# Softplus by ScalarE's own function in both state-space layers, with table loads placed by hand

### Which function is being tuned?

```python
u = silu(conv(in_proj_w @ hidden) + conv_b)
dt_lo, Bm, Cm = split(x_proj_w @ u)
delta = jax.nn.softplus(dt_proj_w @ dt_lo + dt_proj_b)
A = -exp(A_log)
def step(state, xs):                      # 256 positions, 16 states a channel
    dA = jnp.exp(d_t[..., None] * A)
    state = state * dA + (d_t * u_t)[..., None] * B_t[:, None, :]
    return state, einsum('ben,bn->be', state, C_t)
y = (ys + D * u) * silu(z)
```

### What was edited?

Softplus is one ScalarE activation with the function Softplus, from PSUM straight into delta, in both layers. The Abs, Exp, Ln, Relu and Identity passes, VectorE's and GpSimd's correction steps and the additions that formed delta are gone. All table loads are placed by hand: exp set at the start, softplus set behind layer 0's convolution tanh, exp set behind softplus, softplus and exp set again behind layer 0's loop, silu set ahead of the last expert step, and the copy of the Hadamard matrix (hadr) moves there too. Layer 1's softplus moves from the middle of the loop (k = 6 and later) to behind it. The first two products with B in layer 0 are made by VectorE from PSUM, where it was one before, and ScalarE's copy of that first pair is left out; the counts in the waits follow from that.

```diff
             def bmul(ly, k):
-                pool.wait_ge(sm("Bs_ready"), NPAIR * ly + m + 1)
+                pool.wait_ge(sm("Bs_ready"), NPAIR * ly + m)
...
-            def log1p_rest1(part):
-                if part == 0:
-                    pool.wait_ge(sm("plus1_ready"), 1)
-                    plus1 = s_ln.rearrange("p h t -> p (h t)").rearrange("p (k t) -> p k t", t=P)
-                    link(pool.tensor_tensor(plus1, plus1, ones[:].unsqueeze(1).broadcast_to([P, NH * L // P, P]), ALU.subtract))
-                if part == 1:
-                    link(pool.tensor_tensor(s_abs, s_exp, s_ln, ALU.subtract))
-                if part == 2:
-                    pool.wait_ge(sm("relu_ready1"), 1)
-                    pool.tensor_tensor(s_relu, s_abs, s_relu, ALU.add).then_inc(sm("rest1_ready"), 1)
-            for k in range(1, DS):
+            for k in range(2, DS):
                 bmul(0, k)
-                if k in (11, 13, 14):
-                    log1p_rest1((11, 13, 14).index(k))
...
-            def softplus_abs(ly):
+            def tables(name):
+                nc.scalar.preload_act_table_set(name)
+
+            def softplus(ly):
                 act_e.wait_ge(sm(f"pre_done{ly}"), 1)
-                A(s_abs, z_of(ly), ACT.Abs).then_inc(sm(f"abs_ready{ly}"), 1)
-                act_e.wait_ge(sm(f"abs_ready{ly}"), 1)
-                A(s_exp, s_abs, ACT.Exp, scale=-1.0).then_inc(sm(f"exp_ready{ly}"), 1)
-                act_e.wait_ge(sm(f"exp_ready{ly}"), 1)
-            def softplus_rest1():
-                A(s_relu, z_of(1), ACT.Relu).then_inc(sm("relu_ready1"), 1)
-                A(s_ln, s_exp, ACT.Identity, bias=1.0).then_inc(sm("plus1_ready"), 1)
-            def softplus_ln(ly):
-                A(s_ln, s_exp, ACT.Ln, bias=1.0).then_inc(sm(f"ln_ready{ly}"), 1)
+                A(delta[ly], z_of(ly), ACT.Softplus).then_inc(sm(f"delta_ready{ly}"), 1)
             def copy_B0(m):
                 act_e.wait_ge(sm("bb_ready"), m + 1)
-                if m == 0:
-                    act_e.wait_ge(sm("bmul_first"), 1)
-                if m >= 2:
-                    act_e.wait_ge(sm("bmul_done"), 2 * (m - 1) - 1)
+                if m >= 3:
+                    act_e.wait_ge(sm("bmul_done"), 2 * (m - 2))
...
+            tables("exp_and_others")
             act_e.wait_ge(sm("ld_a"), 16)
...
             conv_tanh(0)
+            tables("softplus")
...
             take_proj(0)
-            softplus_abs(0)
-            softplus_ln(0)
-            act_e.wait_ge(sm("ln_ready0"), 1)
-            A(scrap[:], Aneg[:, 0, 0, 0:1], ACT.Exp)
             act_e.wait_ge(sm("zero_ready"), 1)
             for i in range(2):
                 clear_first(i)
+            softplus(0)
+            tables("exp_and_others")
             act_e.wait_ge(sm("delta_ready0"), 1)
             exp_dA(0, 0)
-            copy_B0(0)
             exp_dA(0, 1)
...
-                if k == 6:
-                    softplus_abs(1)
-                if k == 8:
-                    softplus_rest1()
...
-            act_e.wait_ge(sm("rest1_ready"), 1)
-            softplus_ln(1)
-            act_e.wait_ge(sm("ln_ready1"), 1)
-            A(scrap[:], Aneg[:, 0, 0, 0:1], ACT.Exp)
+            tables("softplus")
+            softplus(1)
+            tables("exp_and_others")
             sum_abs(0)
...
+                if s == STEPS - 2:
+                    tables("silu_and_others")
+                    act_e.wait_ge(sm("ld_had"), 16)
+                    A(hadr, had, ACT.Copy).then_inc(sm("hadr_ready"), 1)
...
-            A(scrap[:], Aneg[:, 0, 0, 0:1], ACT.Silu)
-            A(hadr, had, ACT.Copy).then_inc(sm("hadr_ready"), 1)
...
             def spread_B0(m):
-                if m >= 1:
-                    pe.wait_ge(sm("Bs_ready"), m)
+                if m == 1:
+                    pe.wait_ge(sm("bmul_first"), 2)
+                if m >= 2:
+                    pe.wait_ge(sm("Bs_ready"), m - 1)
...
             spread_B0(1)
-            pe.wait_ge(sm("relu_ready0"), 1)
+            pe.wait_ge(sm("delta_ready0"), 1)
             spread_C0(1)
             in_proj1(1)
...
-            def make_delta():
-                v.wait_ge(sm("exp_ready0"), 1)
-                link(v.tensor_scalar(s_abs, s_exp, 1.0, -1.0, ALU.add, ALU.add))
-                link(v.tensor_tensor(s_abs, s_exp, s_abs, ALU.subtract))
-                v.scalar_tensor_tensor(out=s_relu, in0=z_of(0), scalar=0.0, in1=s_abs, op0=ALU.max, op1=ALU.add).then_inc(sm("relu_ready0"), 1)
-                v.wait_ge(sm("relu_ready0"), 1)
-                v.wait_ge(sm("ln_ready0"), 1)
-                v.tensor_tensor(delta[0], s_ln, s_relu, ALU.add).then_inc(sm("delta_ready0"), 1)
-                v.wait_ge(sm("delta_ready0"), 1)
-                v.tensor_tensor(du[0], delta[0], us[0], ALU.mult).then_inc(sm("du_ready0"), 1)
-                v.wait_ge(sm("du_ready0"), 1)
+            def make_du(ly):
+                v.wait_ge(sm(f"delta_ready{ly}"), 1)
+                v.tensor_tensor(du[ly], delta[ly], us[ly], ALU.mult).then_inc(sm(f"du_ready{ly}"), 1)
+
+            def bmul_first(k):
                 v.wait_ge(sm("bb_ready"), 1)
-                v.tensor_tensor(dBu[:, 0], du[0], PS[:, B0, 0:L].unsqueeze(1).broadcast_to([P, NH, L]), ALU.mult).then_inc(sm("bmul_first"), 1)
+                v.tensor_tensor(dBu[:, k], du[0], PS[:, B0, k * L:(k + 1) * L].unsqueeze(1).broadcast_to([P, NH, L]), ALU.mult
+                                ).then_inc(sm("bmul_first"), 1)
...
-            make_delta()
+            make_du(0)
+            v.wait_ge(sm("du_ready0"), 1)
+            for k in range(2):
+                bmul_first(k)
...
-            v.wait_ge(sm("rest1_ready"), 1)
-            v.wait_ge(sm("ln_ready1"), 1)
-            v.tensor_tensor(delta[1], s_ln, s_relu, ALU.add).then_inc(sm("delta_ready1"), 1)
-            v.wait_ge(sm("delta_ready1"), 1)
             v.wait_ge(sm("u1_masked"), 1)
-            v.tensor_tensor(du[1], delta[1], us[1], ALU.mult).then_inc(sm("du_ready1"), 1)
+            make_du(1)
```

More of the change, by code:

```diff
@@ L130, in flamingo_gated_block @@
         zt = sb("zt", [P, NT, D])
-        scrap = sb("scrap", [P, 1])
         us = [sb(f"u{ly}", [P, NH, L])[:] for ly in range(2)]
@@ L152, in flamingo_gated_block @@
         work = sb("work", [P, 4, NH * L])
-        s_abs, s_exp, s_ln, s_relu = [work[:, i].rearrange("p (h t) -> p h t", h=NH) for i in range(4)]
+        s_conv, s_tanh = [work[:, i].rearrange("p (h t) -> p h t", h=NH) for i in range(2)]
         xT = zt[:].rearrange("p j d -> p (j d)").rearrange("p (k t) -> p k t", k=KD)
@@ L365, in conv_first @@
                     act_e.wait_ge(sm("in_done0"), h + 1)
-                    A(s_abs[:, h], PS[:, in_bank[0][h], DC - 1:LP], ACT.Identity,
+                    A(s_conv[:, h], PS[:, in_bank[0][h], DC - 1:LP], ACT.Identity,
                       scale=htap[:, h, DC - 1:DC], bias=htap[:, h, DC:DC + 1]).then_inc(sm("conv_first"), 1)
@@ L372, in conv_tanh @@
                     act_e.wait_ge(sm(f"conv_done{ly}"), h + 1)
-                    A((s_exp, delta[1])[ly][:, h], s_abs[:, h] if ly == 0 else PS[:, in_bank[1][h], 0:L], ACT.Tanh).then_inc(sm(f"conv_tanh{ly}"), 1)
+                    A((s_tanh, delta[1])[ly][:, h], s_conv[:, h] if ly == 0 else PS[:, in_bank[1][h], 0:L], ACT.Tanh).then_inc(sm(f"conv_tanh{ly}"), 1)
             def take_proj(ly):
@@ L409, in copy_BC1 @@
                 act_e.wait_ge(sm("cc1_ready"), m + 1)
-                act_e.wait_ge(sm("bmul_done"), DS + 2 * (m - 1) - 1)
+                act_e.wait_ge(sm("bmul_done"), DS + 2 * (m - 1) - 2)
                 if m >= 2:
@@ L668, in spread_BC1 @@
                 if m >= 1:
-                    pe.wait_ge(sm("Bs_ready"), NPAIR + m)
+                    pe.wait_ge(sm("Bs_ready"), NPAIR + m - 1)
                 for i in range(2):
@@ L920, in conv_taps @@
                             v.wait_ge(sm("conv_part"), NH * (c - 1) + h + 1)
-                        v.scalar_tensor_tensor(out=s_abs[:, h], in0=PS[:, in_bank[0][h], c:c + L], scalar=htap[:, h, c:c + 1],
-                                               in1=s_abs[:, h], op0=ALU.mult, op1=ALU.add
+                        v.scalar_tensor_tensor(out=s_conv[:, h], in0=PS[:, in_bank[0][h], c:c + L], scalar=htap[:, h, c:c + 1],
+                                               in1=s_conv[:, h], op0=ALU.mult, op1=ALU.add
                                                ).then_inc(sm("conv_part" if c < DC - 2 else "conv_done0"), 1)
@@ L927, in make_u @@
                     v.wait_ge(sm(f"conv_tanh{ly}"), h + 1)
-                    v.scalar_tensor_tensor(out=us[ly][:, h], in0=(s_exp, delta[1])[ly][:, h], scalar=1.0,
-                                           in1=s_abs[:, h] if ly == 0 else PS[:, in_bank[1][h], 0:L],
+                    v.scalar_tensor_tensor(out=us[ly][:, h], in0=(s_tanh, delta[1])[ly][:, h], scalar=1.0,
+                                           in1=s_conv[:, h] if ly == 0 else PS[:, in_bank[1][h], 0:L],
```

(6 more changed lines are left out.)

### What did one profiled run look like?

One profiled execution on the slowest core, in us unless ns is written; L12 is line 12 of the kernel. 1 busy time (PEld: TensorE's weight loads), 2 busy tenths in 40 slices (PEclk: granted clock), 3 DMA queues, 4 the chain that ended last, 5 costly groups with the idle time before them and its releaser, 6 DMA issues.

```text
span 219.6 us, 2841 instructions; the slowest of 8 cores (216.2 to 219.6 us)
## 1 busy us (share of the span) xinstructions
PE 202.1 (92%) x1015; PEld 166.4 (76%) x1015; DVE 149.9 (68%) x243; ACT 98.2 (45%) x200; POOL 102.0 (46%) x83
## 2 busy tenths in 40 slices
PE   5996889776799999999999999999999999998894
PEld 4864467553688888888888888888888888876682
DVE  0667699598659487576848749549549548787883
ACT  3529696798321734235453153152245332525231
POOL 1010666399010495564654654655655658050300
PEclk9999659999999999999999999999999999999999
DMA  5999960000000038544444456444440000000000
GB/s 136 236 307 340 349 247 3 0 0 0 3 0 0 0 130 319 177 143 143 146 143 145 143 221 260 143 145 143 143 146 0 0 0 3 0 0 0 0 3 25
DMA packets 4928, 23.84 MB, mean 109 GB/s; under 512 B 809, under 2 KB 937, under 8 KB 4530
## 3 DMA queue, kind: packets, MB, share of 16 engines
q1 hardware_dynamic: 4914, 23.66, 32.0%
HBM read 23.53 MB, written 0.13 MB: 108 GB/s over the span
## 4 chain that ended last, share of the span: by engine, by line
PE 76%; ACT 9%; DVE 6%; POOL 3%; issue 2%; DMA 2%; POOLq 1%; DVEq 0%; ACTq 0%
PE banks L764 38%; PE banks L779 19%; PE banks L682 4%; ACT banks L424 2%; PE banks L604 2%; DMA pa<-in_pa 2%; PE banks L634 1%; PE banks L626 1%; ACT BCs L405 1%; PE banks L646 1%; PE banks L612 1%; POOL dBu L288 1%; PE banks L619 1%; PE banks L671 1%; PE banks L640 1%
## 5 line engine op out<-in xcount | busy, mean ns | idle before, releaser
L764 PE MATMUL banks<-zt,raw 128*128 128x256 f32 x384 | 87.1, 380 | 0.0
L764 PEld LDWEIGHTS banks<-zt,raw 128*128 128x128 f32 x384 | 72.1, 190 | 9.3
L327 POOL TENSOR_TENSOR work<-work 128x512 f32<-128x512 f32 x22 | 37.7, 1711 | 53.8 <-DVE work L1080 53.8
L288 POOL TENSOR_TENSOR dBu<-du,BCs 128x512 f32<-128x512 f32 x31 | 43.3, 1406 | 16.8 <-ACT BCs L405 16.7
L779 PE MATMUL banks<-raw,work 128*128 128x256 f32 x192 | 45.0, 379 | 0.0
L1079 DVE SCALAR_TENSOR_TENSOR work<-work,banks 128x512 f32<-128x512 f32 x24 | 16.5, 686 | 38.2 <-ACT work L532 38.2
L532 ACT ACTIVATE work<-banks 128x512 f32<-128x512 f32 x24 | 14.3, 597 | 62.9 <-PE banks L764 62.9
L779 PEld LDWEIGHTS banks<-raw,work 128*128 128x128 f32 x192 | 36.4, 190 | 5.0
L977 DVE TENSOR_TENSOR_SCAN hs<-dA,dBu 128x512 f32<-128x512 f32 x16 | 21.5, 1345 | 2.6 <-POOL dBu L288 2.6
L977 DVE TENSOR_TENSOR_SCAN hs<-banks,dBu 128x512 f32<-128x512 f32 x16 | 19.5, 1218 | 4.5 <-ACT banks L424 2.6
L682 PE MATMUL banks<-prod,pb 128*128 128x256 f32 x64 | 18.2, 416 | 2.7 <-DVE prod L989 2.7
(11 more groups left out here) (209 smaller groups left out, 206.6 us busy)
## 6 DMA issues: line engine op xcount, KB each, us to landing
raw<-in_experts SPq DMA_DIRECT2D x24, 768.0 KB, 5.0
stage<-in_wffn SPq DMA_DIRECT2D x3, 1024.0 KB, 9.1
pb<-in_pb SPq DMA_DIRECT2D x1, 489.5 KB, 5.8
pb<-in_pb SPq DMA_DIRECT2D x1, 360.0 KB, 4.2
pa<-in_pa SPq DMA_DIRECT2D x1, 306.5 KB, 3.6
hadw<-in_pb SPq DMA_DIRECT2D x1, 256.0 KB, 6.6
out<-u SPq DMA_DIRECT2D x1, 128.0 KB, 1.7
onehot<-in_identb SPq DMA_DIRECT2D x3, 2.0 KB, 3.2
```

Of the source, the lines that this page charges most:

```text
L288: pool.tensor_tensor(dBu[:, n % NB], du[ly], Bs[:, m % 2, k % 2:k % 2 + 1, :].broadcast_to([P, NH, L]), ALU.mult).then_inc(sm("bmul_done"), 1)
L327: pool.tensor_tensor(av, av, combB[:, c % 2:c % 2 + 1, :].broadcast_to([P, SB, L]), ALU.mult).then_inc(sm("wmul_done"), 1)
L764: ins = pe.matmul(PS[:, 2 * g + s % 2, b * L:(b + 1) * L], w4[:, k, g, b * P:(b + 1) * P], xT[:, k, :], start=(k == 0), stop=(k == KD - 1))
```

### How long did it take before?

| what | value |
|---|---|
| time, median of 3 runs | 220.45 us (220.33 to 221.39) |
| span of the profiled execution, slowest core | 219.6 us |
| spans of the 8 cores | 216.2 to 219.6 us |
| PE, PEld busy | 202.1 us (92%), 166.4 us (76%) |
| DVE, ACT, POOL busy | 149.9 us (68%), 98.2 us (45%), 102.0 us (46%) |
| chain that ended last, by engine | PE 76%, ACT 9%, DVE 6%, POOL 3% |
| granted TensorE clock, 24 to 34 us | 0.50 |
| granted TensorE clock, 34 to 64 us | 1.00 |

### Did it help?

The kernel now needs 3.4% less time.

The changed kernel takes 213.07 us (median of 4, 212.27 to 213.82) where the kernel before, measured beside it, takes 220.91 us. The ratio is 0.966, with a 95% interval of 0.9615 to 0.9705: 7.5 us less (6.5 to 8.5). The profiled executions have spans of 211.9 us after and 219.6 us before, on core 5 in both.

A forecast was written before the change was run, and what follows sets the result against it. Bounds: the serial chain from layer 0's step-size projection to its first exponentials, then the VectorE-paced 16-state loop; TensorE bounds the expert stage. Gains 2.9 + 2.1 + 1.5 + 0.3 = 6.8 us, kept at 6.5, gave 213.9 us (212.2 to 216.5).

The forecast's parts named there:

- Layer 0's chain: From layer 0's step-size projection to its first exponentials: one pass and one table load remain, exponentials start 2.9 us earlier.
- moves up by about as much: Layer 1's second in-projection, gating the scan of state 2, no longer waits for B's copy and gains about 2.9 us.
- The gap in the loop: Between scans of states 8 and 9: ScalarE's wait for layer 1's step sizes goes, 3.88 us becomes 1.75, gaining 2.1 us.
- The pace of the later states: Scans of states 9 to 15: without GpSimd's three steps, 2.00 us a state becomes 1.75 us, gaining 1.5 us.
- The tail: Before ScalarE's squares: table load and Hadamard copy go, but TensorE's product ends only shortly before, so 0.3 us gained.
- since the faster loop will find some new wait: Discount on the summed gain for an unnamed new wait in the loop: 6.8 us taken down to 6.5 us.
- The clock as a rival: TensorE's half clock lasts through the loop into the experts' first steps, pacing over 2.1 us a state: gain lost, 222 us.

### Why was the prediction nearly right, and where its steps missed?

The prediction was 213.9 us, with a range of 212.2 to 216.5 us; the kernel took 213.07 us. The direction and the places of the gain were right, but some terms of the sum were off, and one cause was missing: the lower clock that TensorE ran at before. Below, core 5 is the slowest core of both traces, a state is one of the 16 steps of the layer-0 loop, and its scan is VectorE's step in it.

**The main cause.** The kernel is 7.5 us faster (ratio 0.966, interval 0.9615 to 0.9705) because the layer-0 loop starts earlier and runs without a stall: its scan of state 2 comes 3.8 us earlier behind ScalarE's first pass, and the scans of states 8 to 15 take 11.99 us where they took 15.89 us. With layer 0's old form (Abs, Exp, Ln and VectorE's correction) put back alone the changed kernel took 216.57 us (3.5 us more), with layer 1's put back alone 217.04 us (4.0 us more); by the ratios to the kernel before it is 3.1 and 3.6 us. So the two hold nearly all of the gain. That they add up so well is in part luck: the second time holds some 1.5 us that the slowest core of its trace lost behind the loop, at half clock, which the kernel before did not lose there. The expert stage, bound by TensorE, only moved forward: 155.0 us before and 154.8 us after from its first matmul to the end.

**Layer 0's chain, forecast at 2.9 us.** The forecast was that the exponentials follow ScalarE's first pass after 1.9 us instead of 4.8 us; they do, after 1.91 us. The step that failed was the next one, that layer 1's in-projection, which gates the scan of state 2, "moves up by about as much": it started 2.5 us earlier, but the scan of state 2 gained 3.77 us. Before, TensorE idled 2 us ahead of that in-projection, its granted clock then fell to one half (1.2 of 2.4 GHz), and the in-projection took 3.8 us instead of 2.5 us. With the idle time filled by matmuls whose result nobody uses, the kernel before ran that in-projection in 2.5 us and reached state 2 1.2 us sooner. So about 2.5 us of the 3.8 us are the shorter chain, and 1.2 us the clock.

**The gap in the loop, forecast at 2.1 us.** The gap between states 8 and 9 fell from 3.88 us to 1.71 us, 2.17 us, as forecast. The reason was half right. With layer 1's old form back in the changed kernel the gap is 2.8 to 3.0 us, so ScalarE's wait and its two passes are worth 1.1 to 1.3 us; the other 1 us is again the half clock, as the kernel before with its idle time filled has a gap of 2.8 to 2.9 us, and as four cores of the kernel before, whose clock did not stay at half all through, had one of 3.0 us. That 2.17 us met the 2.1 us of the forecast is luck in so far: the forecast had put all of it down to ScalarE's wait. The place in ScalarE's order matters more than the number of passes: the new softplus with its two table loads, put where the old form stood, made the gap 3.4 to 3.6 us and the kernel 215.92 us (2.85 us more than behind the loop).

**The pace of the later states, forecast at 1.5 us.** Six steps went from 12.01 us to 10.28 us, 1.73 us. The forecast took 1.75 us a state as the undisturbed pace, from a stretch before that held a small disturbance itself; it is 1.71 us. GpSimd's three correction steps alone, in the changed kernel, cost 0.56 us, and a late ScalarE alone costs 0.2 us on seven of eight cores. In the old form they come together: the trace with layer 1's form put back shows four scans late, by 0.2, 0.4, 0.4 and 0.7 us, which is the 1.7 us, and each starts 0.1 us behind the end of its GpSimd product. GpSimd had lost its lead over the scans in the gap, where it stood 2.59 us for ScalarE's copy of B.

**The tail, forecast at 0.3 us.** With the silu table load and the Hadamard copy moved ahead, the stretch from TensorE's first product behind the expert stage to its last one takes 19.35 us instead of 19.51 us: 0.16 us, about half of the forecast. It is 19.3 to 19.4 us on all cores of the five traced kernels besides that have the load moved, and 19.5 us with only TensorE's idle time filled, so it goes with the change, though the tail was not put back by itself. ScalarE's squares now wait for TensorE's product, as the forecast had it.

**The rest.** The sum was 6.8 us, taken down to 6.5 us "since the faster loop will find some new wait". It found none: all 13 steps behind state 2 take 1.71 us, on all eight cores. That discount was the wrong way. Added up as they came out, the terms are 8.1 us on the slowest core, of which 0.4 us was lost again in the spans because the first chain began at 16.48 us instead of 16.07 us, a time that differs by more than this between the cores of one run.

**The clock as a rival.** The prediction took the half clock for a danger (222 us, if it lasted) and not for a cost that the kernel before was already paying. Filling the idle time in the kernel before gained 1.2 us (ratio 0.9947, interval 0.9906 to 0.9988). That is 0.3 to 2.1 us. So the clock has a share, but the removed work has the larger one. How much of the 7.5 us is the clock stays open between these 1.2 us and 2.4 us: on core 5 the terms above give 1.2 us at state 2, 0.2 us between states 2 and 8 and 1.0 us in the gap, but when the idle time was filled four cores lost 1.6 us again behind the loop, where they fell to half clock and took 12.5 us instead of 10.9 us for the norm and the logits.

**The second product with B on VectorE.** Undone, with the softplus function kept, it left state 2 of the slowest core 7.50 us behind ScalarE's first pass, the same as with it. The time was 214.12 us (ratio 0.9709, interval 0.9666 to 0.9753), and the interval overlaps with that of the changed kernel. It is no main part of the gain.

**A table load and a pass.** Both kernels show 1.28 us for each table load. In the changed kernel the softplus pass ends at 17.08 us, the load begins at 17.09 us, and the next exponential starts at 18.39 us, 0.02 us after the load has ended.

The Trainium skill, "ScalarE: Activation LUTs", section "What ACT_TABLE_LOAD costs", gives about 1283 ns for the load, and the trace agrees with 1.28 us. The same section adds about 1380 ns of drain for every switch; here the measurement decides, and a switch costs 1.3 us between two passes. It also gives 186 ns + 0.833 ns an element for a pass of any function with immediate scale and bias; an estimate from that is 0.61 us for 512 elements, and the softplus pass took 0.60 us.

### What carries over to other kernels?

When an engine that works in program order is handed work for a later stage, look at what it will wait for at that place, and at whose next operation stands behind it; the same three operations, two table loads and one pass, cost 2.85 us inside this loop and nothing behind it. When a chain is shortened, see what TensorE does meanwhile: idle time ahead of a gating group of matmuls can cost twice, once as waiting (2.0 us here) and once as a lower clock in what follows (1.3 us here), and removing it gave back both. An undisturbed pace is best read from the closest pair of neighbours, not from a mean over a stretch.

### What did the runs show of the hardware?

The half clock didn't come with the program alone. With layer 0's old form put back, TensorE idled 1.9 to 2.2 us ahead of the in-projection on all eight cores, and its clock had fallen to half by then or fell in the in-projection on five of them, where state 2 came 11.3 to 12.5 us behind the start, while on three it stayed full, and state 2 came at 9.86 us. In the changed kernel core 5 showed it between 25 and 29 us, and core 0 showed a granted clock of 1.00 from 24 to 34 us, with the same instructions and much the same idle time. It was cheap where TensorE didn't pace: the six steps from state 2 to state 8 took 10.28 us on core 5 and 10.27 us on core 0. And it moves: filling the idle time ahead of the loop brought it out behind the loop on four cores, at 1.6 us each.

Three added GpSimd steps of 1.27 us (3.8 us of work) made the last scan 0.56 us late. In the changed kernel GpSimd stood 0.92 and 1.35 us between its products in this stretch; with the steps it did not stand there, so its idle time took up 2.3 us, and its lead over the scans the rest.

The place on the clock at which the chain begins differs by up to 2.9 us between the cores of one run (13.18 to 16.07 us before), and the slowest core is mostly one that began late. Stretches of the loop behind state 2 agree between cores to 0.1 us where the clock is the same (10.27 or 10.28 us from state 2 to state 8 on all cores after), and tell a difference of 0.5 us that the times do not. The stretch from the first pass to state 2 is not as even: 7.50 to 8.35 us on the cores of the changed kernel, at full clock until then on all of them.
